# A blockwise triangular inverse inside a gated delta-rule kernel: products with 64 moving columns and standing zeros, and residual rows moved per unit

## The diff under test

The moving operand of a step's product is only the 64 of 128 columns of each chunk that the level moves, so `psP` gets 4x64 columns; the masks keep only those columns. VectorE writes the masked product into the moved columns of a tile of its own for each level and head (`pml`), whose other columns were set to zero once by GpSimd at the start of the phase. Both second matmuls read this tile. The copy of the query projection (`tap`) moves from ScalarE's step 4 to step 3, its convolution on VectorE from steps 7 and 8 to 4 and 7. The tile `resid` ends with the normalisation phase; each unit's rows are loaded from `x1` (first key head) or the output tensor into one of two tiles, and stored after the unit's four additions.

```diff
-        h[:, C16_LEVEL + (l - 1) * P:C16_LEVEL + l * P] = (
-            (row // (2 * m) == col // (2 * m)) & (row % (2 * m) >= m) & (col % (2 * m) < m))
+        below = (row // (2 * m) == col // (2 * m)) & (row % (2 * m) >= m) & (col % (2 * m) < m)
+        h[:, C16_LEVEL + (l - 1) * P // 2:C16_LEVEL + l * P // 2] = below[:, i % (2 * m) < m]
...
+        pml = sb("pml", [P, LEVELS - 1, R, S], F16)
+        rows = [sb(f"rows{i}", [P, CH, H]) for i in range(2)]
...
+            xv, yv = (t.rearrange("(b c p) h -> b p c h", b=B, p=P) for t in (x_dram, y_dram))
+
+            def load_rows(unit):
+
+                sp.dma_start(rows[unit % 2][:], (xv if unit < B else yv)[unit % B]).then_inc(sems["l_x"], 16)
+
+            def store_rows(unit):
+
+                sp.wait_ge(sems["d_y"], WPROD * (unit + 1))
+                sp.dma_start(yv[unit % B], rows[unit % 2][:]).then_inc(out_done, 16)
+
+            def next_rows(unit):
+
+                if unit > 0:
+                    store_rows(unit - 1)
+                    sp.wait_ge(out_done, 16 * unit)
+                if unit + 1 < UNITS:
+                    load_rows(unit + 1)
...
             load_decays(0)
+            load_rows(0)
             for kh in range(NK):
...
+                next_rows(first)
                 sp.wait_ge(sems["p_wo"], R * (kh + 1))
                 load_decays(first + 1)
                 load_decays(first + 2)
+                next_rows(first + 1)
...
                 load_decays(first + 3)
+                next_rows(first + 2)
...
                     load_part(sp, kh + 1, 2, "l_z", w_raw2)
+                next_rows(first + 3)
+                if kh + 1 < NK:
                     sp.wait_ge(sems["p_z"], kh + 2)
                     load_decays(first + B)
...
-            for b in range(B):
-                sp.wait_ge(sems["d_y"], WPROD * (UNITS - B + b + 1))
-                sp.dma_start(yv[b], resid[:, b * CH:(b + 1) * CH, :]).then_inc(out_done, 16)
-            sp.wait_ge(out_done, 16 * B)
+            store_rows(UNITS - 1)
+            sp.wait_ge(out_done, 16 * UNITS)
...
-                            last = mm(ch(psP, c), ch(nlhi[:, g], c), ch(t16[:, g, 0], c))
+                            last = mm(psP[:, c * P // 2:(c + 1) * P // 2], ch(nlhi[:, g], c), half_of(ch(t16[:, g, 0], c), level, 0))
...
-                            nc.tensor.matmul(half_of(ch(psT[g], c), level, 0), ch(t16[:, g, 1], c), half_of(ch(pm[:, g], c), level, 0),
+                            nc.tensor.matmul(half_of(ch(psT[g], c), level, 0), ch(t16[:, g, 1], c), half_of(ch(pml[:, level - 1, g], c), level, 0),
                                              start=False, stop=True, skip_group_check=True)
-                            last = nc.tensor.matmul(half_of(ch(psT[g], CH + c), level, 1), ch(pm[:, g], c),
+                            last = nc.tensor.matmul(half_of(ch(psT[g], CH + c), level, 1), ch(pml[:, level - 1, g], c),
...
+                if has_prep:
+                    steps[3].append(lambda: tap(Q_U))
                 if behind:
                     for h in range(R):
                         steps[3 + 2 * h].append(lambda h=h: gated(j - 1, h))
                 if has_prep:
-                    steps[4].append(lambda: tap(Q_U))
...
-                    row = resid[:, of % B * CH + c, :]
+                    wait(dve, "l_x", 16 * (of + 1))
+                    row = rows[of % 2][:, c, :]
...
+                if has_prep:
+                    steps[4].append(lambda: conv(Q_U, (1,)))
...
-                    steps[7].append(lambda: conv(Q_U, (1, 2)))
+                    steps[7].append(lambda: conv(Q_U, (2, 3)))
...
-                if has_prep:
-                    steps[8].append(lambda: conv(Q_U, (3,)))
...
-                        mask = cst16[:, C16_LEVEL + (level - 1) * P:C16_LEVEL + level * P]
-                        own["d_p"].up(V.tensor_tensor(pm[:, g].rearrange("p (c t) -> p c t", c=CH), psP[:].rearrange("p (c t) -> p c t", c=CH),
-                                                      mask.unsqueeze(1).to_broadcast([P, CH, P]), ALU.mult))
+                        m = 1 << level
+                        mask = cst16[:, C16_LEVEL + (level - 1) * P // 2:C16_LEVEL + level * P // 2].rearrange("p (b m) -> p b m", m=m)
+                        own["d_p"].up(V.tensor_tensor(pml[:, level - 1, g].rearrange("p (c b a m) -> p c b a m", c=CH, a=2, m=m)[:, :, :, 0, :],
+                                                      psP[:, 0:S // 2].rearrange("p (c b m) -> p c b m", c=CH, m=m),
+                                                      mask.unsqueeze(1).to_broadcast([P, CH, P // 2 // m, m]), ALU.mult))
...
+                    nc.gpsimd.memset(pml[:, :, g, :], 0.0)
...
-        resid = ctx.enter_context(nc.sbuf_tensor("resid", [P, NCH, H], F32))
...
+        with nc.sbuf_tensor("resid", [P, NCH, H], F32) as resid:
+            norm_phase(nc, x1, w_ba, dt_bias, a_log, cst_in, resid, x_hi, x_lo, gate_dram, decay_dram)
+        attn_phase(nc, w_qkvz, conv_w, norm_w, w_out, cst_in, cst16_in, x1, x_hi, x_lo, gate_dram, decay_dram, x2)
```

More of the change, by code:

```diff
@@ L56 @@
 C16_LEVEL = 2 * P
-C16_END = C16_LEVEL + (LEVELS - 1) * P
+C16_END = C16_LEVEL + (LEVELS - 1) * P // 2
 class Counted:
@@ L1259, with attn_phase @@
 UNITS = NK * B
-def attn_phase(nc, w_qkvz, conv_w, norm_w, w_out, cst_in, cst16_in, resid, x_hi, x_lo, gate_dram, decay_dram, y_dram):
+def attn_phase(nc, w_qkvz, conv_w, norm_w, w_out, cst_in, cst16_in, x_dram, x_hi, x_lo, gate_dram, decay_dram, y_dram):
     with ExitStack() as ctx:
@@ L1346, in attn_phase @@
         consts_in, half_set, sums_set, out_done = (sem("consts_in"), sem("half_set"), sem("sums_set"), sem("out_done"))
-        names = ["l_taps", "l_wo", "l_gates", "l_gb", "l_kq", "l_v", "l_z",
+        names = ["l_taps", "l_wo", "l_gates", "l_gb", "l_kq", "l_v", "l_z", "l_x",
                  "s_proj", "s_z", "s_ss", "s_ktr", "s_dg", "s_g", "s_kq", "s_p", "s_t", "s_e", "s_t1", "s_v", "s_y", "s_u", "s_o", "s_gtr", "s_w",
@@ L1448, in sp_pass @@
                     load_part(sp, kh + 1, 2, "l_z", w_raw2)
+                next_rows(first + 3)
+                if kh + 1 < NK:
                     sp.wait_ge(sems["p_z"], kh + 2)
                     load_decays(first + B)
-            yv = y_dram.rearrange("(b c p) h -> b p c h", b=B, p=P)
-            for b in range(B):
-                sp.wait_ge(sems["d_y"], WPROD * (UNITS - B + b + 1))
-                sp.dma_start(yv[b], resid[:, b * CH:(b + 1) * CH, :]).then_inc(out_done, 16)
-            sp.wait_ge(out_done, 16 * B)
+            store_rows(UNITS - 1)
+            sp.wait_ge(out_done, 16 * UNITS)
         def pe_pass(pe):
@@ L2347, in phases @@
     with ExitStack() as ctx:
-        resid = ctx.enter_context(nc.sbuf_tensor("resid", [P, NCH, H], F32))
         x_hi = ctx.enter_context(nc.sbuf_tensor("x_hi", [P, HB, TOK], F32R))
         x_lo = ctx.enter_context(nc.sbuf_tensor("x_lo", [P, HB, TOK], F32R))
-        norm_phase(nc, x1, w_ba, dt_bias, a_log, cst_in, resid, x_hi, x_lo, gate_dram, decay_dram)
-        attn_phase(nc, w_qkvz, conv_w, norm_w, w_out, cst_in, cst16_in, resid, x_hi, x_lo, gate_dram, decay_dram, x2)
+        with nc.sbuf_tensor("resid", [P, NCH, H], F32) as resid:
+            norm_phase(nc, x1, w_ba, dt_bias, a_log, cst_in, resid, x_hi, x_lo, gate_dram, decay_dram)
+        attn_phase(nc, w_qkvz, conv_w, norm_w, w_out, cst_in, cst16_in, x1, x_hi, x_lo, gate_dram, decay_dram, x2)
     with ExitStack() as ctx:
```

## The program it belongs to

```
qkvz = x @ W_qkvz                      # x is layer-normalised
q, k, v = silu(causal_conv4(q, k, v)); q, k = rms_norm(q), rms_norm(k)
def step(S, (q, k, v, g, beta)):       # scan over the tokens, per head
    S = S * exp(g)
    delta = (v - k @ S) * beta
    S = S + outer(k, delta)
    return S, q @ S
out = rms_norm(out) * norm_w * silu(z)
x = x + out @ W_out
```

## The kernel as it stood

| | |
|---|---|
| time, median of 3 | 3968.25 us (3964.5 to 3972.33) |
| profiled execution, its time and span | 3972.97 us, 3971.2 us |
| TensorE (PE) busy | 3636.9 us, 92% |
| VectorE (DVE) busy | 2323.1 us, 58% |
| ScalarE (ACT) busy | 2049.1 us, 52% |
| GpSimd (POOL) busy | 2338.4 us, 59% |
| DMA | 140.47 MB, mean 35 GB/s |
| a 1024 KB load (f_xnext), issue to landing | 5.3 us |
| mean granted TensorE clock | 0.977 of full speed |

### Its profile

One profiled execution on the slowest core, in us unless ns is written; L12 is line 12 of the kernel. 1 busy time (PEld: TensorE's weight loads), 2 busy tenths in 40 slices (PEclk: granted clock), 3 DMA queues, 4 the chain that ended last, 5 costly groups with the idle time before them and its releaser, 6 DMA issues. The chain is left out here.

```text
span 3971.2 us, 76984 instructions
## 1 busy us (share of the span) xinstructions
PE 3636.9 (92%) x29348; PEld 3029.6 (76%) x29348; DVE 2323.1 (58%) x4155; ACT 2049.1 (52%) x5168; POOL 2338.4 (59%) x2899
## 2 busy tenths in 40 slices
PE   5995699999999999999999999999999999997798
PEld 4884477878787878887878787878787888786587
DVE  4654356666666666666666666666666666664464
ACT  3432355555555555555555555555555555553243
POOL 2101467676767676767676767676767676763110
PEclk8997799999999999999999999999999999998899
DMA  4323100000000000000000000000000000001521
GB/s 166 97 33 68 50 22 24 23 24 22 23 23 23 23 23 23 23 22 24 22 24 23 24 22 23 23 22 23 21 23 22 23 23 23 22 17 38 176 54 33
DMA packets 142396, 140.47 MB, mean 35 GB/s; under 512 B 84176, under 2 KB 115152, under 8 KB 140880
## 3 DMA queue, kind: packets, MB, share of 16 engines
q1 hardware_dynamic: 136992, 120.16, 10.4%
q0 software_dynamic: 4464, 14.36, 1.0%
q10 hardware_dynamic: 576, 1.03, 0.1%
HBM read 109.11 MB, written 26.21 MB: 34 GB/s over the span
## 5 line engine op out<-in xcount | busy, mean ns | idle before, releaser
L1874 ACT ACTIVATE at_t<-at_inv 128x512 f16<-128x512 f32 x768 | 460.2, 599 | 651.9 <-PE at_inv L1683 651.9
L2061 DVE TENSOR_TENSOR at_pm<-at_prod,at_cst 128x512 f16<-128x512 f32 x768 | 528.0, 688 | 137.0 <-PE at_prod L1462 109.0
L1462 PE MATMUL at_proj<-x_hi,at_w_hi 128*128 128x512 f32 x1024 | 438.6, 428 | 16.3 <-POOL at_w_lo L2135 16.3
L1462 PE MATMUL at_proj<-x_lo,at_w_hi 128*128 128x512 f32 x1024 | 422.2, 412 | 0.0
L1462 PE MATMUL at_proj<-x_hi,at_w_lo 128*128 128x512 f32 x1024 | 417.4, 408 | 0.0
L1462 PE MATMUL at_prod<-at_t,at_nlhi 128*128 128x128 f16 x3584 | 367.8, 219 | 19.8 <-ACT at_t L1872 12.8
L1462 PE MATMUL at_proj<-at_w_hi,x_hi 128*128 128x256 f32 x1024 | 309.8, 303 | 61.5 <-DVE at_cv_q L1984 61.4
L1681 PEld LDWEIGHTS at_inv<-at_pm,at_t 128*128 128x128 f16 x3072 | 203.0, 97 | 178.8 <-DVE at_pm L2061 98.7
L2033 DVE TENSOR_TENSOR resid<-at_misc,resid 128x512 f32<-128x512 f32 x256 | 177.1, 692 | 264.2 <-PE at_misc L1462 261.7
L2220 POOL TENSOR_TENSOR at_gt_lo<-at_cst,at_gates 128x512 fp32r<-128x512 f32 x256 | 262.0, 1045 | 116.8 <-PE at_misc L1462 116.6
L1681 PE MATMUL at_inv<-at_pm,at_t 128*128 128x64 f16 x3072 | 290.4, 195 | 30.8 <-DVE at_pm L2061 3.5
(11 more groups left out here) (291 smaller groups left out, 10716.1 us busy)
## 6 DMA issues: line engine op xcount, KB each, us to landing
at_gb<-decays SPq DMA_DIRECT2D x64, 512.0 KB, 3.7
at_e<-w_qkvz SPq DMA_DIRECT2D x32, 512.0 KB, 3.7
ffn_weights<-ffn_w SPq DMA_DIRECT2D x1, 11776.0 KB, 36.2
ffn_w<-ffn_weights POOLq DMA_DIRECT2D x4, 2688.0 KB, 23.9
at_gb<-w_qkvz SPq DMA_DIRECT2D x16, 512.0 KB, 3.6
at_gb<-w_out SPq DMA_DIRECT2D x16, 512.0 KB, 3.6
f_xnext<-x_in SPq DMA_DIRECT2D x4, 1024.0 KB, 5.3
f_xres<-x_res SPq DMA_DIRECT2D x4, 1024.0 KB, 5.3
```

Of the source, the lines that this page charges most:

```text
L1462: return nc.tensor.matmul(out, lhsT, rhs, start=start, stop=stop)
L1874: own["a_t"].up(A(grown(t16[:, s % R].rearrange("p a t -> p (a t)"), s // R), grown(psT[s % R], s // R), ACT.Copy))
L2061: own["d_p"].up(V.tensor_tensor(pm[:, g].rearrange("p (c t) -> p c t", c=CH), psP[:].rearrange("p (c t) -> p c t", c=CH), mask.unsqueeze(1 ...
```

## A guess before measuring

TensorE, busy 2717 of 2860 us, was taken to bound the scan phase, alternating with waits for VectorE's mask in the inverse's steps. About 195 us removed and 45 given back led to 3820 us, between 3740 and 3890.

## On the chip

Run time went down by 2.4%.

The changed kernel takes 3873.07 us (median of 4, 3868.54 to 3880.7) against 3970.29 us (median of 4, 3964.5 to 3973.34) for the kernel before: a ratio of 0.9759, with a 95% interval of 0.9739 to 0.9779. That is 97 us less; the forecast was 148 us less, 3820 us, with a range of 3740 to 3890.

A forecast was written before the change was run, and what follows sets the result against it.

The forecast's parts named there:

- products 75: In the inverse's steps, four products of 64 columns take 0.28 us, not 0.39: 0.1 us in 768 steps, 75 us.
- mask 85: VectorE's mask in a step falls from 0.69 to about 0.46 us; of TensorE's 99 and 70 us idle, 85 go.
- convolution 35: The query's convolution moves forward; of TensorE's 61 and 54 us of waiting for it, 35 us come back.
- gave 45 back: About 45 us lost again as shorter steps bring up the gated output's chain and GpSimd sooner, and the zero fill delays the start.
- the gated output's chain: ScalarE, VectorE and GpSimd between two transposes; comes up sooner with shorter steps, within the 45 us given back.
- GpSimd: Engine busy 2002 of 2860 us in the scan phase; comes up sooner with shorter steps, within the 45 us given back.
- the zero fill: Delays the start by some 5 us, within the 45 us given back.
- The row transfers: Residual rows go as 1 MB transfers, 5.3 us elsewhere, with most of a unit's 51 us available; priced at nothing.
- the strongest way to a slower kernel: Queue waiting for stores issues decay loads 5 us late in 64 units: 320 us, about 4140 us; chance of slower 0.04.

## Afterwards

### Why the prediction was right, and its two large terms off

The time, 3873 us, fell inside the range (3740 to 3890 us) and on the side that was forecast, but 97 us were gained and not 148. The forecast took 195 us off (products 75, mask 85, convolution 35) and gave 45 back. Measured one by one, the three are worth 109 to 114 us and together 97. So what was taken off was some 80 us too large, and by this account what was given back (12 to 17 us) some 30 too large. That the second error hid part of the first is luck: with 15 us given back the forecast would have been about 3790 us, 83 under the measured time, and its range reached 70 us up.

- **Main cause: the shorter mask.** The inverse's steps alternate between TensorE and a VectorE mask, so a mask of 0.420 us and not 0.688 shortens the wait. With the short mask and nothing else of use (products 128 columns wide again, the query's convolution at its old place; the row transfers stayed, which cost nothing that can be seen) the kernel took 3906.9 us against 3973.5: 67 of the 97 us. The forecast took 0.46 us for the mask, worked out with the help of another kind of operation on 128 columns, and its 85 us added up two kinds of idle time at one weight load, 99 us of waiting for the mask and 70 of "issue". The first fell to 2.7 us. The second did not fall, it rose to 86.9: a shorter mask does not shorten it.
- **The earlier convolution of the query** was priced at 35 us. It brought 32 alone (3941.3 against 3973.5 us), and put back at its old place in the changed kernel it cost 20 (3893.1 against 3873.1). In the forecast it was a part of 61 and 54 us of waiting; these are one wait, seen on the matmul side and on the weight-load side of TensorE (60.9 of the 61.5 us of the matmul side lie within idle time of the weight loads). All of it went, and a part was given back: VectorE's first pass now stands ahead of a mask (idle at the mask's weight load 178.8 to 193.5 us with this move alone), and the clock fell in 12 of the 15 last units of a key head.
- **The step that failed most: the narrow products**, forecast at 0.1 us in each of 768 steps, 75 us. The 0.1 us are real, four products took 0.28 and not 0.39 us. But with wide products put back the changed kernel took 3888.1 us against 3873.1, so they are worth 10 to 15 us. TensorE reached the next wait sooner. In four of the twelve steps the output products follow each other after 2.44 us with either width, bound by one PSUM bank and VectorE's addition from it; over the span the waits of the weight loads grew by 43 us in five places, the one for the mask by 13 and the one for this bank by 12. How the rest of the 75 us was lost stays open. That TensorE is 95% busy in the phase did not make its own time the bound in each step. The Trainium skill, page "TensorE: Matmul & The Clock Gate", section "Back-to-back issue gap", gives for an isolated matmul about 60 cycles up to 64 columns and 134 at 128; at 2.4 GHz that is an estimate of 25 and 56 ns. The trace agrees at 128, where the products of a step start 56 ns apart, and is 4 ns above with 64 columns, 29 ns. This prices the products, not the chain around them.
- **What was given back** was forecast at 45 us, for the gated output's chain, GpSimd and the zero fill. The 12 to 17 us above are only what the parts lose by standing together; what each gives back by itself is in its own figure already, so no run measures this term as the forecast meant it. What the trace shows of what it named: idle time at the weight loads of the gated output's transposes 24.3 to 34.8 us, and for its low half 29.8 to 33.8; the zero fill took GpSimd twice 2.65 us, and the first unit began 1.4 us later (471.2 against 469.8). The largest loss was in a place that the forecast named only as GpSimd. In three units of four, 2.4 us were gained, which would be 150 us in 64 units, the forecast's own sum. The fourth, in which GpSimd also splits the next key head's value and gate weights, cost some 50 us of that: GpSimd reached the scales of k late, TensorE waited 2.3 us for the normalised k (0.36 before), and around the end of this wait the granted clock went from 2.4 to 1.2 GHz for 3.4 us or twice that in 12 of 15 such units, each 1.2 to 2.7 us longer for it. With half of the gate weights' split moved behind those scales no half clock was left and the kernel took 3845.8 us, 27 less; but the unit still took 49.0 us against 47.1 to 47.7, with GpSimd busy for 18 us without a gap. So GpSimd's order is shown as the cause of the half clock and of these 27 us; that its load in this unit causes the rest is read from the trace and not tried.
- **The row transfers** were priced at nothing, as they have most of a unit (49.7 us; the forecast said 51). Without 60 of the 64 loads and 60 of the 64 stores the kernel took 3878.7 us, no less. That the queue's waits would delay the decay loads, the strongest way to a slower kernel, did not come about.
- **The parts don't add up simply.** Mask alone 67, convolution alone 32, products 10 to 15 give 109 to 114 us, against 97 together. Mask and convolution alone add up to 99 us and bring 85 when both are in (products wide). By the lengths of the units, 10 of these 14 us are missing in the first three units of a key head, where no clock falls, and only 3 in the last: the half clock isn't the main reason, and which waits take the 10 us was not worked out.

### What to carry to other kernels

Price a shortened instruction at its full saving only in the steps where it stands in the chain that ends the step; look, step by step, for the engine or the single buffer that is waited for next, even when the busy share is 95%. In a loop whose rounds are not alike, count the round with the most work on a side engine by itself: a gain in the others can turn into a wait there. And don't add the waits of TensorE's matmul side to those of its weight-load side, nor "issue" to the wait for an engine.

### What the runs showed of the hardware

TensorE's clock fell to 1.2 GHz in the middle of a phase in which TensorE is 96% busy, with single waits for the normalised k of 1.1 to 2.3 us (in 5 of 15 units with a wait of 1.1 to 1.2 us, in 12 with 1.5, in 12 or 13 with 2.1 to 2.3, in none with 0.96 or less); it fell between 1.0 us before and 1.4 us behind the end of the wait. The length of a single wait does not decide it: behind waits of 1.07 to 1.17 us for the query's convolution (62 units, convolution at its old place in the changed kernel) and of 1.27 to 1.30 us for the decay masks (15 units, split moved) it never fell. What else it takes stays open. A busier TensorE did not lose it: with the wait for k cut to 0.40 us it was 1.00 from 1048 to 3440 us. The Trainium skill, page "TensorE: Matmul & The Clock Gate", section "Why this matters for your kernels", advises against idle gaps of TensorE between bursts of matmuls, to avoid throughput drops in the middle of a kernel. The trace agrees with the kind of cause: with the wait for k cut from 2.30 to 0.40 us, the half clock went from 12 of 15 units to none. A last unit with one such stretch of 3.4 us took 51.1 us and one without 49.7: 1.4 us lost, less than half of the stretch. VectorE's mask out of PSUM took 0.688 us with 512 columns and 0.420 with 256: halving the columns took off 39%.
